# A new order of steps, loads and PSUM banks in an eight-core kernel of two graph convolutions and two attentions

### Which function is being tuned?

```python
h = relu(layernorm(x)); x = x + L0(h, adj)      # two DiGCN layers (s = 0, 1)
h = relu(layernorm(x)); x = x + L1(h, adj)      # masked attention, 12 heads (s = 2)
h = relu(layernorm(x)); x = x + L2(h, adj)      # two directed layers (s = 3, 4)
h = relu(layernorm(x)); x = x + L3(h, adj)      # attention with bias adj, 12 heads (s = 5)

# L0, each layer: u = h h^T / sqrt(D); a = softmax(u) * adj; attn = a / sum(a)
#   hl, hs, hr = h Wl^T + bl, h Ws^T + bs, h Wr^T + br
#   ctx = (attn * upper) hl + diag(attn) hs + (attn * lower) hr; h = relu(layernorm(ctx) * g + beta)
# L1: q, k, v = h Wq + bq, h Wk + bk, h Wv + bv; scores = q k^T / sqrt(32) + beta * adj, masked where adj == 0
#   h = softmax(scores) v
# L2, each layer: ml, mr, hh = h Wleft^T, h Wright^T, h Wlin^T + b
#   u = (h ml^T on and above the diagonal, h mr^T below it) / sqrt(D); a = exp(u) * adj; attn = a / sum(a)
#   h = relu(layernorm(attn hh) * ln_a + ln_b)
# L3: q, k, v as in L1 with Wq^T, Wk^T, Wv^T, bv; scores = q k^T / sqrt(D) + adj; h = softmax(scores) v; h = h Wo^T + bo
```

### Which lines change?

The lists of the five engines get another order, and the PSUM banks of many TensorE steps are others. No step is added, removed or altered, and the code that executes the lists is the same. The list of SyncE (sync) is shown whole, the others with their beginning and end.

```diff
--- before.py
+++ after.py
@@ -62,113 +62,113 @@
 SCHEDULE = {
     "sync": (
-        "ldx.0.0 ldx.0.1 ldw.0.0 lda.0.3 ldw.1.0 ldx.0.3 ldt.0.2 ldx.0.2 lda.0.0 ldw.2.0 ldr.0.0 ldw.3.0 lda.0.1 "
-        "ldw.4.0 ldr.1.0 ldt.0.1 lda.0.2 ldb.0.0 ldw.6.0 ldw.5.0 ldw.8.0 ldw.7.0 ldw.10.0 ldr.2.0 ldw.9.0 ldw.12.0 "
-        "ldr.3.0 dt11.2.0 dt12.2.0 ldt.0.0 ldw.11.0 dt00.2.0 dt10.2.0 dt01.2.0 dt02.2.0 ldw.13.0 ldt.0.3 dt01.2.1 "
-        "dt02.2.1 dt00.2.1 dt11.2.1 dt10.2.1 dt12.2.1 dt10.2.2 dt11.2.2 dt12.2.2 dt02.2.2 dt00.2.2 dt01.2.2 ldw.14.0 "
-        "dt10.2.3 dt12.2.3 dt11.2.3 dt00.2.3 dt01.2.3 dt02.2.3 ldr.4.0 ldw.16.0 ldw.15.0 ldw.18.0 ldw.17.0 ldr.5.0 "
-        "dt01.5.0 dt00.5.0 dt02.5.0 dt12.5.0 dt10.5.0 dt11.5.0 dt00.5.1 dt01.5.1 dt12.5.1 dt02.5.1 dt10.5.1 dt11.5.1 "
-        "dt01.5.2 dt02.5.2 dt00.5.2 dt10.5.2 dt11.5.2 dt12.5.2 dt01.5.3 dt00.5.3 dt02.5.3 dt10.5.3 dt11.5.3 dt12.5.3 "
-        "st0.5.0 st1.5.0 st0.5.1 st0.5.2 st0.5.3 st1.5.1 st1.5.2 st1.5.3"
+        "ldx.0.0 ldx.0.1 ldw.0.0 ldw.1.0 ldx.0.3 ldx.0.2 lda.0.0 ldw.2.0 ldr.0.0 lda.0.1 ldt.0.2 lda.0.3 ldt.0.3 "
+        "ldb.0.0 ldw.4.0 ldw.3.0 ldw.6.0 lda.0.2 ldw.5.0 ldt.0.1 ldw.8.0 ldr.1.0 ldw.7.0 ldw.10.0 ldr.2.0 ldw.9.0 "
+        "ldw.12.0 ldw.11.0 dt11.2.0 dt01.2.0 dt10.2.0 dt12.2.0 dt00.2.0 dt02.2.0 dt02.2.1 dt01.2.1 dt00.2.1 dt11.2.1 "
+        "dt12.2.1 dt10.2.1 ldt.0.0 ldr.3.0 ldw.13.0 dt12.2.2 dt10.2.2 dt11.2.2 dt01.2.2 dt00.2.2 dt02.2.2 dt11.2.3 "
+        "ldw.14.0 dt12.2.3 dt10.2.3 dt01.2.3 dt00.2.3 dt02.2.3 ldw.15.0 ldw.16.0 ldr.4.0 ldw.18.0 ldw.17.0 ldr.5.0 "
+        "dt02.5.0 dt01.5.0 dt00.5.0 dt10.5.0 dt12.5.0 dt11.5.0 dt01.5.1 dt00.5.1 dt11.5.1 dt10.5.1 dt02.5.1 dt12.5.1 "
+        "dt02.5.2 dt01.5.2 dt00.5.2 dt10.5.2 dt12.5.2 dt11.5.2 dt02.5.3 dt00.5.3 dt01.5.3 dt11.5.3 dt10.5.3 dt12.5.3 "
+        "st1.5.1 st0.5.0 st1.5.0 st0.5.3 st0.5.1 st0.5.2 st1.5.2 st1.5.3"
     ),
     "tensor": (
-        "T.0.0@01 T.0.1@23 u.0.0@0 hl.0.0@45 u.0.1@2 hl.0.1@01 A.0.0@3 hr.0.0@67 A.0.1@2 T.0.3@01 hr.0.1@45 T.0.2@67 "
-        "u.0.3@3 hs.0.0@01 u.0.2@6 cx.0.0@45 hl.0.2@01 hs.0.1@45 hl.0.3@23 cx.0.1@01 hr.0.3@23 A.0.3@4 A.0.2@5 "
-        "T.1.0@01 hr.0.2@67 u.1.0@0 hl.1.0@45 hs.0.2@67 cx.0.2@45 T.1.1@67 hr.1.0@23 u.1.1@1 hs.0.3@67 hl.1.1@01 "
-        "A.1.0@4 hs.1.0@67 T.1.2@01 cx.0.3@23 u.1.2@0 cx.1.0@45 hr.1.1@23 A.1.1@0 hr.1.2@67 T.1.3@45 hl.1.2@01 "
...
-        "u.4.3@2 k.5.0@01 q.5.0@23 A.4.3@0 sc0.5.0@1236 cx.4.3@45 T.5.1@01 v.5.0@23 sc1.5.0@4567 k.5.1@01 T.5.2@45 "
-        "q.5.1@67 k.5.2@45 sc0.5.1@2367 q.5.2@01 sc1.5.1@2367 v.5.1@45 v.5.2@23 sc0.5.2@0167 T.5.3@45 pv0.5.0@2 "
-        "pv1.5.0@3 sc1.5.2@0167 q.5.3@45 k.5.3@01 pv0.5.1@2 OT0.5.0@3 OT1.5.0@6 sc0.5.3@0147 v.5.3@56 pv1.5.1@4 "
-        "sc1.5.3@0127 OT0.5.1@5 pv0.5.2@6 wo1.5.0@2 pv1.5.2@7 OT0.5.2@6 wo0.5.0@3 wo0.5.1@7 OT1.5.1@4 pv0.5.3@5 "
-        "wo1.5.1@4 OT1.5.2@3 OT0.5.3@5 wo0.5.2@6 pv1.5.3@5 wo0.5.3@2 OT1.5.3@5 wo1.5.2@3 wo1.5.3@2"
+        "T.0.0@01 T.0.1@23 u.0.0@0 hl.0.0@45 u.0.1@1 hl.0.1@23 A.0.0@1 hr.0.0@67 T.0.3@45 hs.0.0@01 A.0.1@6 T.0.2@23 "
+        "u.0.3@7 hr.0.1@45 cx.0.0@23 u.0.2@0 hs.0.1@67 hl.0.2@45 hl.0.3@01 A.0.2@4 hr.0.2@23 T.1.0@01 cx.0.1@67 "
+        "hs.0.2@23 cx.0.2@67 u.1.0@0 hl.1.0@45 A.0.3@1 hr.0.3@23 T.1.1@45 hr.1.0@67 u.1.1@1 hs.1.0@45 hl.1.1@67 "
+        "A.1.0@1 hs.0.3@23 T.1.2@67 cx.0.3@01 u.1.2@6 hr.1.1@23 A.1.1@7 cx.1.0@01 hr.1.2@45 hl.1.2@23 T.1.3@01 "
...
+        "cx.4.2@67 k.5.0@45 q.5.0@67 A.4.3@4 sc0.5.0@3567 cx.4.3@01 T.5.1@01 v.5.0@23 sc1.5.0@4567 k.5.1@01 T.5.2@23 "
+        "q.5.1@45 k.5.2@67 sc0.5.1@0145 v.5.1@23 q.5.2@01 sc1.5.1@2345 v.5.2@67 T.5.3@01 sc0.5.2@2345 pv0.5.0@6 "
+        "pv1.5.0@7 sc1.5.2@2345 q.5.3@01 k.5.3@23 OT1.5.0@7 pv0.5.1@4 sc0.5.3@0235 v.5.3@67 pv1.5.1@5 sc1.5.3@0123 "
+        "OT0.5.0@6 pv0.5.2@7 OT1.5.1@5 wo1.5.0@0 pv1.5.2@5 wo1.5.1@7 OT0.5.2@4 OT0.5.1@6 OT1.5.2@5 wo0.5.0@1 "
+        "pv0.5.3@2 wo0.5.1@6 OT0.5.3@2 wo0.5.2@4 pv1.5.3@1 wo0.5.3@5 OT1.5.3@1 wo1.5.2@0 wo1.5.3@1"
     ),
     "scalar": (
-        "ln.0.0 wh.0.0 ln.0.1 Th.0.0 wh.1.0 Th.0.1 ue.0.0 wh.2.0 rs.0.0 ue.0.1 Ah.0.0 hlh.0.0 ln.0.3 hlh.0.1 Th.0.3 "
-        "ln.0.2 wh.4.0 Ah.0.1 wh.3.0 Th.0.2 hrh.0.0 hrh.0.1 ue.0.2 ue.0.3 wh.6.0 rs.1.0 zy.0.0 hlh.0.3 hlh.0.2 wh.8.0 "
-        "Ah.0.3 Ah.0.2 Th.1.0 wh.5.0 hrh.0.2 zy.0.1 hlh.1.0 hrh.0.3 Th.1.1 ue.1.0 ue.1.1 wh.7.0 zy.0.2 Ah.1.0 hrh.1.0 "
-        "Th.1.2 hlh.1.1 zy.0.3 ue.1.2 Ah.1.1 hrh.1.1 Th.1.3 hlh.1.2 zy.1.0 hrh.1.2 wh.10.0 Ah.1.2 ue.1.3 hlh.1.3 "
...
-        "ex12.5.2 ex02.5.2 kh.5.3 ph02.5.2 Oh1.5.0 ex10.5.2 ph10.5.2 Oh0.5.0 ex11.5.2 ph12.5.2 ph11.5.2 ex01.5.3 "
-        "ex00.5.3 ph01.5.3 ph00.5.3 ex02.5.3 vh.5.3 ph02.5.3 ex10.5.3 Oh0.5.1 ph10.5.3 ex11.5.3 ph11.5.3 ex12.5.3 "
-        "ph12.5.3 Oh0.5.2 Oh1.5.1 Oh0.5.3 Oh1.5.2 Oh1.5.3"
+        "ln.0.0 wh.0.0 ln.0.1 Th.0.0 Th.0.1 wh.1.0 ue.0.0 wh.2.0 ln.0.3 ue.0.1 rs.0.0 Ah.0.0 hlh.0.0 Th.0.3 ln.0.2 "
+        "wh.4.0 hrh.0.0 Ah.0.1 Th.0.2 wh.3.0 hlh.0.1 ue.0.3 wh.6.0 hrh.0.1 wh.5.0 ue.0.2 zy.0.0 Ah.0.2 hlh.0.2 "
+        "hrh.0.2 hlh.0.3 Th.1.0 rs.1.0 wh.8.0 zy.0.1 Ah.0.3 hlh.1.0 wh.7.0 Th.1.1 ue.1.0 hrh.0.3 ue.1.1 zy.0.2 Ah.1.0 "
+        "hrh.1.0 wh.10.0 Th.1.2 hlh.1.1 zy.0.3 ue.1.2 Ah.1.1 hrh.1.1 Th.1.3 hlh.1.2 zy.1.0 hrh.1.2 Ah.1.2 ue.1.3 "
...
+        "ph00.5.2 qh.5.3 ph02.5.2 ph01.5.2 kh.5.3 Oh1.5.0 ex11.5.2 ex10.5.2 ph11.5.2 ex12.5.2 ph10.5.2 ph12.5.2 "
+        "ex01.5.3 ex02.5.3 vh.5.3 ph02.5.3 ex00.5.3 ph01.5.3 ph00.5.3 Oh1.5.1 ex11.5.3 Oh0.5.0 ph11.5.3 ex10.5.3 "
+        "ph10.5.3 ex12.5.3 ph12.5.3 Oh0.5.1 Oh1.5.2 Oh0.5.2 Oh0.5.3 Oh1.5.3"
     ),
     "vector": (
-        "x0.0.0 xa.0.0 xv.0.0 x0.0.1 xa.0.1 xn.0.0 xv.0.1 xn.0.1 wl.0.0 Tl.0.0 x0.0.3 wl.1.0 xa.0.3 um.0.0 un.0.0 "
-        "Tl.0.1 xv.0.3 sb1.2.0 sm1.0.0 x0.0.2 xa.0.2 um.0.1 sm2.0.0 xv.0.2 sm3.0.0 un.0.1 sm4.0.0 xn.0.3 sb1.2.3 "
-        "wl.2.0 hlb.0.0 sm1.0.1 sm2.0.1 sm3.0.1 dg.0.0 xn.0.2 sm4.0.1 hlb.0.1 Al.0.0 Tl.0.3 hrb.0.0 dg.0.1 hrb.0.1 "
-        "wl.4.0 Tl.0.2 Al.0.1 um.0.3 hsb.0.0 um.0.2 cc.0.0 cb.0.0 un.0.2 un.0.3 wl.3.0 sm1.0.2 ca.0.0 sm2.0.2 sb1.2.2 "
...
-        "pr0.5.1 pf0.5.1 ma0.5.3 sn0.5.3 ab01.5.3 ab00.5.3 pn0.5.1 ab02.5.3 vb.5.3 ma1.5.3 ab10.5.3 sn1.5.3 ab11.5.3 "
-        "ab12.5.3 pr0.5.2 pf0.5.2 pn0.5.2 Ol0.5.0 pr1.5.2 pr1.5.1 Ol0.5.1 pf1.5.2 pn1.5.2 pf1.5.1 pn1.5.1 Ol1.5.1 "
-        "wf0.5.1 pr0.5.3 pf0.5.3 wf0.5.0 pn0.5.3 Ol0.5.2 Ol0.5.3 wf1.5.0 wf0.5.2 pr1.5.3 pf1.5.3 pn1.5.3 Ol1.5.2 "
-        "wf1.5.1 wf0.5.3 Ol1.5.3 wf1.5.2 wf1.5.3"
+        "x0.0.0 xa.0.0 xv.0.0 xn.0.0 x0.0.1 xa.0.1 xv.0.1 xn.0.1 wl.0.0 Tl.0.0 x0.0.3 Tl.0.1 xa.0.3 xv.0.3 um.0.0 "
+        "x0.0.2 un.0.0 xa.0.2 xv.0.2 sm1.0.0 sm2.0.0 sm3.0.0 sb1.2.0 xn.0.3 um.0.1 sm4.0.0 un.0.1 wl.2.0 wl.1.0 "
+        "sm1.0.1 dg.0.0 hlb.0.0 sm2.0.1 xn.0.2 sm3.0.1 Al.0.0 sm4.0.1 hlb.0.1 hrb.0.0 Tl.0.3 wl.4.0 um.0.3 Tl.0.2 "
+        "Al.0.1 wl.3.0 un.0.3 hsb.0.0 hrb.0.1 cc.0.0 cb.0.0 um.0.2 ca.0.0 cv.0.0 un.0.2 wl.6.0 be.0.0 sm1.0.2 zn.0.0 "
...
+        "pf0.5.0 kl.5.3 Ol1.5.0 pn0.5.0 ma0.5.3 sn0.5.3 ab01.5.3 pr0.5.1 ab02.5.3 vb.5.3 pr1.5.1 ab00.5.3 pf1.5.1 "
+        "pn1.5.1 ma1.5.3 ab11.5.3 sn1.5.3 pr0.5.2 pf0.5.1 Ol1.5.1 pf0.5.2 pn0.5.2 ab10.5.3 Ol0.5.0 pr1.5.2 pn0.5.1 "
+        "pf1.5.2 ab12.5.3 pn1.5.2 Ol0.5.1 pr0.5.3 pf0.5.3 pn0.5.3 Ol0.5.2 wf0.5.0 wf0.5.1 wf1.5.1 Ol0.5.3 wf1.5.0 "
+        "Ol1.5.2 pr1.5.3 pf1.5.3 pn1.5.3 wf0.5.3 Ol1.5.3 wf0.5.2 wf1.5.2 wf1.5.3"
     ),
     "gpsimd": (
-        "xp.0.0 xp.0.1 xp.0.3 lw.3.2 xp.0.2 hll.0.0 am.0.0 hll.0.1 hrl.0.0 lw.3.1 hrl.0.1 am.0.1 cp.0.0 zg.0.0 zo.0.0 "
-        "hll.0.2 hll.0.3 am.0.2 cp.0.1 hrl.0.2 zg.0.1 zo.0.1 hrl.0.3 am.0.3 hll.1.0 cp.0.2 zg.0.2 zo.0.2 am.1.0 "
-        "hrl.1.0 hll.1.1 cp.0.3 zg.0.3 zo.0.3 am.1.1 hrl.1.1 cp.1.0 hll.1.2 zg.1.0 zo.1.0 hrl.1.2 cp.1.1 am.1.2 "
...
-        "vw.5.1 pl00.5.2 pl01.5.2 pl02.5.2 xb.5.1 pl10.5.2 pl12.5.2 pl11.5.2 xb.5.3 pl01.5.3 pl00.5.3 pl02.5.3 vw.5.3 "
-        "pl10.5.3 pl11.5.3 pl12.5.3"
+        "xp.0.0 xp.0.1 xp.0.3 xp.0.2 lw.3.2 hll.0.0 am.0.0 hrl.0.0 hll.0.1 am.0.1 hrl.0.1 cp.0.0 zg.0.0 zo.0.0 "
+        "hll.0.2 am.0.2 hrl.0.2 hll.0.3 cp.0.1 zg.0.1 zo.0.1 lw.3.1 hll.1.0 am.0.3 cp.0.2 hrl.0.3 zg.0.2 zo.0.2 "
+        "hrl.1.0 am.1.0 hll.1.1 cp.0.3 zg.0.3 zo.0.3 am.1.1 cp.1.0 hrl.1.1 hll.1.2 zg.1.0 zo.1.0 hrl.1.2 cp.1.1 "
...
+        "vw.5.2 pl00.5.2 pl02.5.2 pl01.5.2 xb.5.2 pl11.5.2 pl10.5.2 pl12.5.2 vw.5.3 pl02.5.3 pl00.5.3 pl01.5.3 "
+        "pl11.5.3 pl10.5.3 pl12.5.3 xb.5.1"
     ),
 }
```

### What did one profiled run look like?

The page is one execution under the profiler, slowest core; times in us unless marked ns, Lnnn a source line. Parts: engine busy times, 40 slices in busy tenths (PEclk is TensorE's granted clock), DMA queues, the critical chain, the costliest instruction groups (busy, mean ns, idle before and its releaser), DMA issues.

```text
span 391.1 us, 9053 instructions; the slowest of 8 cores (383.3 to 391.1 us)
## 1 busy us (share of the span) xinstructions
PE 343.6 (88%) x3440; PEld 251.1 (64%) x3440; DVE 314.7 (80%) x1037; ACT 241.1 (62%) x490; POOL 254.1 (65%) x205
## 2 busy tenths in 40 slices
PE   0969999979999889878999989999999598879697
PEld 0637656646667657657777868768787376557464
DVE  3776897767898697898884787568779989998975
ACT  2557444414336489778999464464664589978851
POOL 3126486774798877878969664567637474776840
PEclk9998999989999969969999999999999789979799
DMA  7991222010202005974469312202100025485974
GB/s 185 282 255 35 97 77 62 3 61 0 82 0 62 0 3 126 174 143 95 80 146 134 91 60 63 62 1 62 42 1 2 1 28 70 69 132 77 138 160 144
DMA packets 59035, 32.31 MB, mean 83 GB/s; under 512 B 51696, under 2 KB 55920, under 8 KB 58992
## 3 DMA queue, kind: packets, MB, share of 16 engines
q1 hardware_dynamic: 58992, 31.73, 37.0%
HBM read 17.57 MB, written 1.57 MB: 49 GB/s over the span
## 4 chain that ended last, share of the span: by engine, by line
PE 40%; DVE 21%; ACT 4%; issue 3%; POOL 2%; DMA 1%; SPq 0%; DVEq 0%
PE psum L917 12%; PE psum L918 12%; PE psum L919 12%; DVE scores L740 6%; PE psum L945 3%; DVE abs_h L753 2%; DVE p_lo L529 2%; ACT scores L888 1%; DVE hT_lo L583 1%; DVE w_lo L529 1%; DMA stage_w<-weights 1%; DVE work L603 1%; ACT work L812 1%; POOL x_cur L464 1%; POOL er L508 1%
## 5 line engine op out<-in xcount | busy, mean ns | idle before, releaser
L917 PE MATMUL psum<-w_hi,hT_hi 128*128 128x384 f16 x264 | 88.7, 336 | 7.7 <-DVE work L603 3.2
L918 PE MATMUL psum<-w_lo,hT_hi 128*128 128x384 f16 x264 | 88.4, 335 | 0.0
L919 PE MATMUL psum<-w_hi,hT_lo 128*128 128x384 f16 x264 | 88.3, 334 | 0.0
L917 PE MATMUL psum<-hT_hi,w_hi 128*128 128x256 f16 x288 | 81.4, 283 | 4.2 <-DVE hT_lo L583 3.7
L918 PE MATMUL psum<-hT_lo,w_hi 128*128 128x256 f16 x288 | 81.3, 282 | 0.0
L919 PE MATMUL psum<-hT_hi,w_lo 128*128 128x256 f16 x288 | 81.1, 282 | 0.0
L508 POOL TENSOR_TENSOR er<-scores,er 128x512 f16<-128x512 f32 x48 | 55.0, 1160 | 21.3 <-ACT er L801 21.1
L888 ACT ACTIVATE scores<-scores,max_h 128x128 f32<-128x128 f32 x192 | 59.6, 389 | 3.9 <-DVE abs_h L753 2.6
L502 POOL TENSOR_TENSOR p_lo<-work,p_hi 128x768 f16<-128x768 f32 x24 | 40.2, 1675 | 17.9 <-ACT p_hi L801 17.9
L442 POOL TENSOR_TENSOR work<-work,row 128x768 f32<-128x768 f32 x16 | 31.4, 1963 | 28.2 <-ACT work L812 28.2
L801 ACT ACTIVATE p_hi<-work 128x768 f16<-128x768 f32 x32 | 26.6, 837 | 37.1 <-DVE work L603 24.7
(11 more groups left out here) (122 smaller groups left out, 891.2 us busy)
## 6 DMA issues: line engine op xcount, KB each, us to landing
stage_w<-weights SPq DMA_DIRECT2D x19, 576.0 KB, 4.2
row<-rows SPq DMA_DIRECT2D x2, 960.0 KB, 9.5
x_cur<-x SPq DMA_DIRECT2D x4, 384.0 KB, 8.0
out<-work SPq DMA_DIRECT2D x8, 192.0 KB, 2.0
row<-rows SPq DMA_DIRECT2D x2, 576.0 KB, 3.8
eT<-er SPq DMA_TRANSPOSE x48, 3.3
adj_s<-adj SPq DMA_DIRECT2D x4, 128.0 KB, 7.5
lower<-adj_T SPq DMA_DIRECT2D x4, 128.0 KB, 6.6
```

Of the source, the lines that this page charges most:

```text
L917: nc.tensor.matmul(dst, lhs[0], rhs[0], start=first, stop=False)
L918: nc.tensor.matmul(dst, lhs[0], rhs[1], start=False, stop=False)
L919: return nc.tensor.matmul(dst, lhs[1], rhs[0], start=False, stop=last)
```

### How long did it take before?

| what | value |
|---|---|
| time, median of 3 runs | 391.86 us (391.35 to 391.91) |
| the profiled execution | 392.83 us |
| its span on the slowest core (core 6) | 391.1 us |
| spans of the eight cores | 383.3 to 391.1 us |
| busy TensorE / VectorE / ScalarE / GpSimd | 343.6 / 314.7 / 241.1 / 254.1 us |
| the same as shares of the span | 88% / 80% / 62% / 65% |
| chain that ended last: TensorE / VectorE / ScalarE | 40% / 21% / 4% |

### What was predicted before the run?

TensorE was taken to bound most of the kernel, VectorE the end. Gains of 0.9 + 0.4 + 1.0 = 2.3 us off 391.86 gave 389.6 us, range 385.0 to 394.0.

### Faster or slower?

New time over old: 0.975, so faster.

The new order takes 382.49 us (median of 4 runs, 381.28 to 383.19) where the kernel before took 391.88 us (median of 4 runs, one more than in the table above): a ratio of 0.975, 95% interval 0.971 to 0.979, or about 9.4 us less. The forecast was 389.6 us with a range of 385.0 to 394.0.

What follows compares the result with a forecast made beforehand.

Steps and rivals of the forecast that it cites:

- the start: First pair's shift put ahead of second pair's statistics: first normalization, transpose and projection about 1.1 us earlier, counted as 0.9.
- earlier inputs: All four x pairs loaded before most adjacency and mask loads: 0.4 us back of TensorE's 3.49 us early idle time.
- an earlier load of weight 11: Middle stage: load issued ahead of the transposes, ScalarE's 1.34 us wait goes; up to 1.34 us gained, counted as 1.0.
- TensorE as the bound of the first layers: Early part: TensorE bounds, busy for 14.51 of 18 us.
- The premise that the work is unchanged and only idle time can go: Whole kernel: same work, so only TensorE's 47.5 us of idle time can go or come back.
- The strongest case against a gain: Tail VectorE steps placed ahead, or weight 11 delaying transposes: two added TensorE waits of 2.5 us give about 394.5 us.
- the reordered tail: Near the end, VectorE fills the stage to 99%, little left to pack: put at zero, either sign possible.

### Why the gain was four times the forecast

The forecast was a gain of 2.3 us (0.9 at the start, 0.4 from earlier inputs, 1.0 from an earlier load of weight 11, nothing in the last layer), and 9.4 us came. The direction was right, and so was TensorE as the bound of the first layers. The premise that the work is unchanged and only idle time can go was not: of the 10.3 us by which the median span of a core shrank, TensorE's idle time gave 3.3 and its busy time, for the same 3440 instructions, 5.6.

**Main cause.** The gain is made in layers 0 and 1, by the joint new order of steps, banks and loads. With that front part alone the kernel took 384.68 us, 7.4 us less than before by its ratio of 0.981 (4.4 to 10.5 by its interval), out of 9.4 us in all. Up to the end of layer 1 TensorE idles for 12.0 us instead of 16.5 (medians of eight cores) and has, from about 16 us on, no time at the lower clock instead of 3.4 us; together 4.5 + 3.4/2 = 6.2 of the 6.4 us of lead at that place.

**The step that failed: the prediction counted only 0.4 us for all of TensorE's idle time in the first layers.** It saw 3.49 us idle between 12 and 30 us and no more than that. The waits of TensorE from 16 to 120 us, which it did not list, were 7.2 us on the slowest core (5.1 to 7.3 over the cores), two of them 3.0 and 2.7 us long; after the change they were 1.5 us, and TensorE is busy for 17.85 of the 18 us from 12 to 30. Both long waits end with VectorE, and the lists explain them: a step stands ready on TensorE, but the bank that it needs, or its input, is to be served by a VectorE step that is queued behind unrelated ones. At the first of them VectorE had itself stood 1.91 us for bias rows that had just been loaded; at the second, two small instructions ahead of the step took 1.90 and 1.75 us. What was saved arrived at the end: with the new front alone the lead was 6.9 us at the end of layer 1 and 7.5 at the last product, and behind layer 1 TensorE idled about as long as before (29.0 and 28.2 us).

**The start: 0.9 us forecast, 0.1 had.** The idea was that the first shift no longer waits behind the second pair's statistics. It came true, from 8.00 to 6.34 us, and the first transpose moved from 9.61 to 7.98. But the second pair's transpose started at 11.80 instead of 11.86, because ScalarE splits weight 0 in between, and it starts that at about 9.4 us in both, after the change as soon as the weight has landed. The first product followed at the same time. A transfer held the next join, and the sum had not followed the chain that far.

**The order of the loads as such: no gain.** The prediction gave the earlier inputs 0.4 us by themselves. With the new loads alone the old kernel took 409.08 us, and with the old loads the new kernel took 395.16 us. Loads and steps are one order: each in-order list, the loads' too, stands behind a step of another. Put singly, either half is slower than before.

**Weight 11: the wait went, the gain did not show.** The prediction gave 1.0 us for a load of weight 11 ahead of the transposing transfers instead of behind two of them. ScalarE's wait for it, 1.34 us on core 6 and up to 2.4 on the others, is gone. TensorE nevertheless took 85.0 us instead of 82.2 from the end of layer 1 to the last product with v in layer 2, by the medians, so layer 2 gave 2.8 us back: it idled 13.8 us there instead of 11.6 and was at the lower clock for 10.2 us instead of 6.8. One new wait there is on TensorE (core 2):
```profile
160.46 0.18 PE L917 MATMUL psum<-val_hi,eT 128*128 128x33 f16 x1 [2.21 <-DMA eT<-er]
```
On the eight cores this wait is 1.8 to 2.4 us, where it was at most 0.8 before. The new TensorE list takes the product of the pair's first graph (j = 0) first, and the new SyncE list has two of that graph's transposes last. With the old order in layer 2 behind the new front the lead went only from 6.9 to 6.3 us. The strongest case against a gain had been two added waits of 2.5 us, in the tail and at the transposes; one of 2.21 us for a transpose appeared, in layer 2, and was outweighed.

**The last layer at zero: not refuted for its own order, wrong for the stretch.** The prediction put the reordered tail at nothing, because VectorE fills it to 99%. With the old order of the last layer alone put back the kernel took 383.22 us, 0.7 us above 382.49, less than either spread, so the times show no gain of that order. The stretch itself became shorter. From the first product with k in layer 5 to the last product TensorE took 88.0 us before, 87.5 with the new front alone, 84.4 with all new but the order of this layer, and 82.8 with the whole change. It idled for 15.3 us in all four, and was at the lower clock for 18.8, 17.1, 11.9 and 6.8 us. So what is saved there goes with the clock, and 3.6 of the 5.2 us came without the new order of that layer.

**The clock, which the sum left out.** Over the whole kernel TensorE spent 27.4 us at 1.2 GHz before and 17.1 after (medians, without the first 16 us or so, of which the profile has no record), and at that level it does half the work (with two steps moved, 128x384 matmuls follow each other by 0.32 us at 36 us and by 0.16 at 37), so 3.3 us less idle and 10.3/2 = 5.2 us from the clock make 8.5 of the 10.3 us by which the median span shrank. In the front the lower clock came right behind the long waits, where it came: 0.72 on average from 82 to 88 us on core 6, behind the wait of 2.66, but on four of the eight cores the same wait had nothing of the kind behind it. For the 6.8 us less at the lower clock between the new front alone and the whole change, the runs show the fact and not the reason: idle time is the same (44.0 and 44.2 us), and what in the later layers' order spares the clock stays open. So does the share of the middle layers against the last in the time of the whole kernel; the times of 384.68, 383.22 and 382.49 us lie in overlapping intervals.

**What stays open.** Whether the bank numbers or the order of steps weigh more in the front was not separated. With one TensorE step and one VectorE step moved the old kernel took 391.13 us, 1.8 us less by its ratio of 0.995 (0.4 to 3.2 by its interval), and TensorE's idle time stayed at 16.5 us up to the end of layer 1; the other 5 us and more need the rest of the reordering.

### What carries over to other kernels?

When a kernel changes only in order, list the waits of the bounding engine over the whole stretch in which it is nearly full, also where it idles just a few per cent: a wait there that really goes, and is not passed to the next step, was worth about its length at the end here, and more where the clock had fallen behind it. Follow each to the step that ends it and read what stands ahead of that step in its own list; a PSUM bank whose reader is queued behind unrelated steps is such a place. Do not take busy time as fixed work: here over half of the saving was busy time of the bounding engine. Treat the lists of all engines and of the transfers as one order: a part that is moved alone hands its wait to the next step, or stops the whole.

### What did the runs show of the hardware?

Small VectorE instructions can be stretched over nearly a whole GpSimd instruction. In the kernel before, on core 6, a VectorE instruction that reads two tiles of SBUF, the engines' common on-chip memory, and takes 0.28 us at 80.08 us took 1.90 us at 78.25, beside a GpSimd instruction of 1.92 us. One of 128x2 elements, which takes about 0.15 us elsewhere, took 1.75 us beside the next one of 1.94 us. The Trainium skill, page "SBUF — State Buffer", section "SBUF: two separate sides", says that VectorE and GpSimd share one pair of ports as an exclusive lock, held for a whole instruction, and that a VectorE operation with two SBUF inputs can be blocked by a GpSimd operation that reads SBUF. The trace agrees: both stretched instructions have two SBUF inputs and end within 0.15 us of the GpSimd instruction.

How much time goes so depends on the order. The pages of the profile show VectorE busy for 312.6 us with the new front alone and 305.1 us with the new order up to the last layer, for the same 1037 instructions (312.5 and 306.8 by the medians of the eight cores):
```profile
PE 338.0 (89%) x3440; PEld 248.4 (65%) x3440; DVE 312.6 (82%) x1037; ACT 240.9 (63%) x490; POOL 257.8 (68%) x205
```
```profile
PE 337.2 (89%) x3440; PEld 249.2 (65%) x3440; DVE 305.1 (80%) x1037; ACT 241.1 (63%) x490; POOL 254.1 (67%) x205
```
An estimate from the traces, of what VectorE instructions took beyond the quicker ones of their form while a GpSimd instruction ran, gives 26.0 and 19.9 us for these two, 27.4 for the kernel before and 18.6 after the change. The times of the two differ by 1.5 us only (384.68 and 383.22), and TensorE's idle time by 0.7 us (44.0 and 43.3). The two stretched instructions above counted because they stood ahead of the VectorE step that was to free TensorE's bank.
